# Paired values matmuls and an unrolled second attention, a stock score pass, and one transpose bank of every fourth pass copied by VectorE

## The chip, the core and the metric

The kernel runs on one core of a Trainium2 chip. The metric is the device time of one execution in microseconds (us). TensorE (PE) multiplies, VectorE (DVE), ScalarE (ACT) and GpSimd (POOL) work beside it, each on its own queue in program order, and they meet only at semaphores: an instruction that waits holds up all that stands behind it on its engine.

## The reference, cut to what matters

Two layers of gated cross attention with a feed-forward block behind each, on x of 4 x 256 x 256 and a context of 4 x 512 x 256. The change touches both attentions.

```python
# first attention: 16 heads of 16, all 1024 queries against all 2048 keys
q = _fq_sym(q * scale, axis=-1); k = _fq_sym(k, axis=-1); v = _fq_sym(v, axis=2)
attn = softmax(einsum('bhqd,bhkd->bhqk', q, k))
attn = _fq_unsigned(attn, axis=-1)          # rounded to 255 steps of the row's largest
out = einsum('bhqk,bhkd->bhqd', attn, v)
...
# second attention, for each of 4 batches: 16 query heads of 128, 4 key/value heads, 256 queries, 512 keys
q = _rmsnorm(q, qn_w); k = _rmsnorm(k, kn_w)
probs = softmax(einsum('bhsd,bhed->bhse', q, k) * scale + mask)
out = einsum('bhse,bhed->bhsd', probs, v)   # then out @ Wo
```

## The kernel before

The program is written engine by engine, so the order of each queue is the order of the calls, and every hand-over is a semaphore. It runs in stages: projections for the first attention, the first attention, the keys and values of the second, the output projection and feed-forward block of layer 0, the second attention, and the feed-forward block of layer 1.

**First attention.** There are 128 passes u, one for each of 8 query tiles (128 queries) and 16 heads h, u = 16 * tile + h. Of a pass:
- PE `scores` (L457) makes the 128 x 2048 scores in PSUM banks 0 and 1 (half 0) and 2 and 3 (half 1), two passes ahead of their use.
- DVE `least` (L1143), called for half 0 and for half 1, scales a half, writes it to `nS` (two buffers) and takes its minimum; half 1 carries on from the minimum of half 0. It is a custom operation with static operands, so `tile_consts` (L1151, L1152) copies each tile's scales into fixed places, and a one-column memset (L1041) stands ahead of each.
- POOL `exponent_bias` (L277) turns the minimum into a bias. ACT `exps` (L862) makes the exponentials as 16-bit integers in `e16`.
- PE `transposes` (L475) turns the 16 blocks of 128 x 128 into banks 4 and 5. ACT `evict` (L869) copies both banks to `PT` with one instruction. PE `values` (L487) multiplies them with the values. Banks 4 and 5 have no second copy, so the transposes of a pass wait for the eviction of the pass before.
- DVE `heads_out` (L1158 to L1163) scales and stores eight finished heads, twice a tile.

The queues run staggered. ACT's order is exps(u+1), evict(u). PE's is transposes(u), values(u-1), scores(u+3, half 0) once least(u+2, half 0) is done, scores(u+3, half 1) once least(u+2, half 1) is done. DVE's is least(u+2, half 0), least(u+2, half 1). Each engine loops over the tiles with 16 passes written out in the body.

**Second attention.** Head n = 16 * batch + h of the 64 has two units j = 2n and 2n + 1, its two halves of 128 queries. Of a head, PE makes the queries (`queries`, L637, two matmuls of 256 columns) and their squared sums (`query_squares`, L648). Of a unit it makes the scores (`scores1`, L658, 512 columns), transposes the probabilities (`p_columns`, L667), multiplies with the values (`values1`, L680, four matmuls of 128 columns) and projects (`project1`, L690, 256 columns). ACT copies the queries (L946, L947), makes the exponentials (L954), copies the transposed probabilities to `sP` (`p_copy`, L962) and the output to `oT1` (`o_copy`, L972). DVE turns squared sums into mean squares (L1316), scales and masks the scores (L1327), takes their maximum (L1330) and divides by the sum (L1335, L1336); between two units it puts a step of other work (`input_step`, `weight_step`, quantizing for the last block). POOL raises the mean squares to the power of -1/2 (L318) and copies the values of four heads from `v1` to a fixed buffer `vs` (L313), since PE's weight operand comes from a fixed address inside the loop.

PE and ACT loop over the four batches with 32 units in the body. DVE writes batch 0 out and loops over the other three. In all of them the batch is a register, and heads beyond the last one are computed for nothing at the end.

Of the kernel before, what the change touches and what calls it, by code (L numbers as in the profile page):

```python
# [5 lines left out]
def build_flamingo(nc, x_d, ctxT_d, mask_d, rows_d, cols_d, Wq0_d, Wkv0_d, Wp0_d, w1T_d, w3T_d, w2T_d,  # L6
# [30 lines left out]
    with ctx:  # L37
# [62 lines left out]
        nsq = view(take(NU + 10), [NU + 10])  # L100
        lnq = view(take(NU + 10), [NU + 10])
# [9 lines left out]
        k1T_flat = view(r1, [G1 * TK])  # L111

        v1 = view(r1 + 8192, [NK + SE // P, G1 * HD1])
# [33 lines left out]
        xqT = view(on_at, [NB + 1, NC, 2 * P])  # L147
# [4 lines left out]
        sP = view(w0 + 2048, [2, SE // P, P])  # L152
        qT1 = view(w0 + 3072, [4, 2 * P])
        qsq = view(w0 + 4096, [2, 2 * P])
        oT1 = view(w0 + 4608, [2, P])
        vs = view(w0 + 4864, [2, SE // P, P])
# [8 lines left out]
        def bank(k, dt=f32):  # L165
# [20 lines left out]
        sc_done, mx_a, nb_read, nb_ready, exp_done, tr_done, ev_done, pv_done, o_used, tile_seq = (  # L186
            sem(n) for n in ("sc_done", "mx_a", "nb_read", "nb_ready", "exp_done", "tr_done", "ev_done", "pv_done", "o_used", "tile_seq"))
# [7 lines left out]
        q_mm, q_T, q_ss, q_ms, q_r, v_ready = (sem(n) for n in ("q_mm", "q_T", "q_ss", "q_ms", "q_r", "v_ready"))  # L195
# [35 lines left out]
        def _(po):  # L231
# [19 lines left out]
            po.memset(st[:, 503:504], 0.0).then_inc(l_pv, 9)  # L251
            po.memset(st[:, 505:506], 0.0).then_inc(y_used, 2)
# [56 lines left out]
            def values(b, g):  # L309

                po.wait_ge(l_pv, NJ * b + 8 * g + 1)
                at = b * (SE // P) + (SE // P if g == G1 else 0)
                po.tensor_copy(vs[:, g % 2], v1[:, bass.ds(at, SE // P), (g % G1) * HD1:(g % G1 + 1) * HD1]).then_inc(v_ready, 1)  # L313

            def query_norm(b, h):
                po.wait_ge(q_ms, H1 * b + h + 1)
                k = 2 * (h % 4)
                po.tensor_tensor(st[:, 248 + k:250 + k], st[:, 240 + k:242 + k], st[:, 128:130], op=ALU.pow).then_inc(q_r, 1)  # L318

            po.wait_ge(v1_b, NK)  # L320
            po.wait_ge(k1_ev, NK)
            values(0, 0)
            for h in range(3):
                query_norm(0, h)
# [5 lines left out]
            def turn(b, first=False):  # L330
                for h in range(H1):
                    if h % 4 == 1:
                        values(b, h // 4 + 1)
                    if h == 1 and not first:
                        input_norm(b - 1)
                    query_norm(b, h + 3)

            turn(0, first=True)
            with po.Fori(1, NB) as b:
                turn(b)  # L340
# [11 lines left out]
        def _(pe):  # L352
# [116 lines left out]
            def transposes(u, h):  # L469

                pe.wait_ge(exp_done, u + 1)
                if not isinstance(u, int) or u > 0:
                    pe.wait_ge(ev_done, u)
                for kb in range(NK):
                    last = nc.tensor.transpose(bank(4 + kb // 8, f16)[:, kb % 8 * P:(kb % 8 + 1) * P],  # L475
                                               e16[:, h % 2, kb * P:(kb + 1) * P].bitcast(f16), idh)
                last.then_inc(tr_done, 1)

            def values(tile, u, h):

                half = h // 8
                pe.wait_ge(ev_done, u + 1)
                if h % 8 == 0:
# [10 lines left out]
            def step(tile, h, more=True):  # L494

                u = tile * H0 + h
                transposes(u, h)
# [131 lines left out]
            def queries(b, h):  # L629

                n = H1 * b + h
                if not isinstance(n, int) or n:

                    pe.wait_ge(q_ms, n)
                hw = h % H1
                for c in range(NC):
                    last = nc.tensor.matmul(bank(0)[:, 0:2 * P], Wq1[:, c, hw * HD1:(hw + 1) * HD1],  # L637
                                            xqT[:, bass.ds(b + h // H1, 1), c, :].rearrange("p a n -> p (a n)"),
# [3 lines left out]
            def query_squares(b, h):  # L642

                n = H1 * b + h
                pe.wait_ge(q_T, n + 1)
                for a in range(2):
                    at = 2 * P + a
                    last = nc.tensor.matmul(bank(0)[:, at:at + 1], qsq[:, h % 2, a * P:(a + 1) * P], ones[:, 0:1], start=True, stop=True)  # L648
                last.then_inc(q_ss, 1)

            def scores1(b, j):
                h, a = j // 2, j % 2
                n = NJ * b + j
                if a == 0:
                    pe.wait_ge(q_T, H1 * b + h + 1)
                if not isinstance(n, int) or n >= 2:
                    pe.wait_ge(l_s, n - 1)
                nc.tensor.matmul(bank(1 + j % 2), qT1[:, h % 4, a * P:(a + 1) * P],  # L658
                                 k1T_flat[:, bass.ds((b + h // H1) * SE + (h % H1) // 4 * TK, SE)], start=True, stop=True).then_inc(l_qk, 1)

            def p_columns(b, j):
                n = NJ * b + j
                pe.wait_ge(l_p, n + 1)
                if not isinstance(n, int) or n >= 2:
                    pe.wait_ge(l_pt, n - 1)
# [4 lines left out]
            def values1(b, j):  # L670
                n = NJ * b + j
                pe.wait_ge(l_pt, n + 1)
                if not isinstance(n, int) or n:

                    pe.wait_ge(l_o, n)
                g = j // 8
                if j % 8 == 0:
                    pe.wait_ge(v_ready, G1 * b + g + 1)
# [859 lines left out]
```

## Time and profile before

| What | us |
|---|---|
| median of 3 runs | 1240.77 |
| the runs | 1240.66 to 1242.03 |
| the profiled execution | 1239.35 |
| its span, first to last instruction | 1237.6 |

| Stage (us from the span's start) | what runs |
|---|---|
| 115 to 500 | first attention |
| 500 to 676 | keys and values of layer 1, feed-forward block of layer 0 |
| 676 to 1125 | second attention |
| 1125 to 1237 | feed-forward block of layer 1 |

The span is 1.75 us shorter than the execution's own time. Over the span PE is busy 82%, DVE 78%, ACT 62% and POOL 13%, but these are means over stages with different limits, so each stage is read by itself.

### The profile page before, as it was taken

To read this page: it belongs to the slowest core of one execution; us is meant where nothing else is said; L and a number is where in the kernel's file an instruction comes from. 1 tells how busy PE (TensorE), PEld (TensorE's weight loads), DVE (VectorE), ACT (ScalarE), POOL (GpSimd) and SP (SyncE) were. 2 spreads that over 40 slices of the span, in tenths; PEclk is the share of its full clock that TensorE was granted. 3 is DMA by queue.
4 is the path that set the end of the run, shared out by engine and by line. 5 is a ranking of instruction groups with operands and counts; after the bars stand their busy time and mean duration, and the time that the engine had idled before them with its cause. 6 is when DMAs were issued, how large, how long until landed. Compare 5 with 4: busy or idle time off the path is not lost.

```text
span 1237.6 us, 24722 instructions
## 1 busy us (share of the span) xinstructions
PE 1020.8 (82%) x8400; PEld 726.0 (59%) x8400; DVE 960.1 (78%) x2147; ACT 773.3 (62%) x1233; POOL 158.1 (13%) x289
## 2 busy tenths in 40 slices
PE   3575888888888887996987999999989989996453
PEld 2343555555555555443875688888878878884222
DVE  5967999999999999563443578888878877886996
ACT  0667999999999999342111566666656656664221
POOL 5510000000000000122000111111111111110111
PEclk8987999999999999897998999999999999998665
DMA  4400000000000000300003000000000000000000
GB/s 136 149 1 1 2 1 0 0 0 0 0 0 0 0 1 1 137 0 1 1 0 102 1 1 1 2 1 1 1 2 0 0 2 1 1 1 0 9 13 13
DMA packets 11428, 17.93 MB, mean 14 GB/s; under 512 B 608, under 2 KB 8032, under 8 KB 11104
## 3 DMA queue, kind: packets, MB, share of 16 engines
q1 hardware_dynamic: 7472, 11.27, 2.7%
q10 hardware_dynamic: 3888, 5.91, 1.4%
q8 instruction: 23, 0.38, 0.1%
q14 instruction: 45, 0.37, 0.1%
HBM read 16.14 MB, written 1.05 MB: 14 GB/s over the span
## 4 chain that ended last, share of the span: by engine, by line
issue 64%; PE 18%; POOL 6%; ACT 5%; DVE 4%; DMA 1%; POOLq 1%; ACTq 0%; DVEq 0%
PE PS L585 3%; PE PS L680 2%; PE PS L658 2%; POOL arena L318 2%; ACT arena L862 2%; POOL arena L277 1%; PE PS L529 1%; PE PS L637 1%; PE PS L535 1%; PE PS L594 1%; PE PS L667 1%; PE PS L690 1%; ACT arena L869 1%; ACT arena L794 1%; DVE arena L1143 1%
## 5 line engine op out<-in xcount | busy, mean ns | idle before, releaser
L1143 DVE CUSTOM_DVE_ANT_0 arena<-PS,arena 128x1024 f32<-128x1024 f32 x256 | 333.3, 1312 | 5.0
L862 ACT ACTIVATE arena<-arena 128x2048 int16<-128x2048 f32 x128 | 255.5, 1996 | 7.5 <-POOL arena L277 7.3
L457 PE MATMUL PS<-arena 128*128 128x512 bf16 x512 | 154.3, 386 | 31.6 <-DVE arena L1143 29.8
L475 PEld LDWEIGHTS PS<-arena 128*128 128x128 f16 x2048 | 119.0, 98 | 89.1 <-issue 82.3
L475 PE MATMUL PS<-arena 128*128 128x128 f16 x2048 | 137.0, 220 | 34.8 <-ACT arena L869 34.5
L680 PE MATMUL PS<-arena 128*128 128x128 f32 x1032 | 141.5, 280 | 0.0
L658 PE MATMUL PS<-arena 128*128 (+1 forms) x262 | 136.5, 603 | 0.0
L680 PEld LDWEIGHTS PS<-arena 128*128 128x128 f32 x1032 | 130.8, 192 | 3.8 <-ACT arena L962 0.2
L869 ACT ACTIVATE arena<-PS 128x1024 int32<-128x1024 int32 x128 | 129.2, 1009 | 2.5 <-PE PS L475 2.5
L972 ACT ACTIVATE arena<-PS,arena 128x128 f32<-128x128 f32 x129 | 47.4, 367 | 92.2 <-PE PS L680 89.3
L1327 DVE SCALAR_TENSOR_TENSOR arena<-PS,arena 128x512 f32<-128x512 f32 x131 | 97.4, 743 | 1.8 <-POOL arena L318 0.8
L318 POOL TENSOR_TENSOR arena<-arena 128x2 f32<-128x2 f32 x67 | 46.6, 696 | 391.1 <-DVE arena L1316 391.1
L954 ACT ACTIVATE arena<-arena 128x512 f32<-128x512 f32 x131 | 93.8, 716 | 3.5 <-DVE arena L1330 3.2
L1330 DVE TENSOR_REDUCE arena<-arena 128x1 f32<-128x512 f32 x131 | 89.9, 686 | 4.5
L962 ACT ACTIVATE arena<-PS 128x512 f32<-128x512 f32 x130 | 77.6, 597 | 15.6 <-PE PS L667 7.2
L667 PE MATMUL PS<-arena 128*128 128x128 f32 x520 | 78.8, 274 | 9.8 <-DVE arena L1336 9.8
L457 PEld LDWEIGHTS PS<-arena 128*128 (+1 forms) x512 | 30.4, 97 | 95.9 <-DVE arena L1143 92.0
L690 PE MATMUL PS<-arena 128*128 128x256 f32 x256 | 77.2, 384 | 0.0
L277 POOL TENSOR_TENSOR arena<-arena 128x1 f32<-128x1 f32 x128 | 24.2, 189 | 396.6 <-DVE arena L1143 396.6
L1335 DVE RECIPROCAL arena<-arena 128x1 f32<-128x1 f32 x130 | 21.2, 163 | 66.9 <-ACT arena L954 65.8
L637 PEld LDWEIGHTS PS<-arena 128*128 128x128 f32 x268 | 51.8, 194 | 36.2 <-issue 30.9
L637 PE MATMUL PS<-arena 128*128 (+1 forms) x268 | 70.9, 388 | 0.9 <-ACT arena L910 0.7
(176 smaller groups left out, 1630.4 us busy)
## 6 DMA issues: line engine op xcount, KB each, us to landing
arena<-in_ctxT SPq DMA_DIRECT2D x4, 512.0 KB, 10.6
arena<-in_Wq SPq DMA_DIRECT2D x1, 2048.0 KB, 7.9
arena<-in_Wo SPq DMA_DIRECT2D x1, 2048.0 KB, 13.3
arena<-in_x ACTq DMA_DIRECT2D x1, 1024.0 KB, 9.7
arena<-in_Wg SPq DMA_DIRECT2D x1, 1024.0 KB, 5.7
arena<-in_Wu SPq DMA_DIRECT2D x1, 1024.0 KB, 8.2
arena<-in_Wd SPq DMA_DIRECT2D x1, 1024.0 KB, 10.1
out<-arena SPq DMA_DIRECT2D x8, 128.0 KB, 1.7
```

Of the source, the lines that this page charges most:

```text
L457: last = nc.tensor.matmul(bank(2 * half + n), QT[:, bass.ds(u, 1), :].rearrange("p a b -> p (a b)"), kT[:, (h % H0) // 2, half * 1024 + n ...
L475: last = nc.tensor.transpose(bank(4 + kb // 8, f16)[:, kb % 8 * P:(kb % 8 + 1) * P], e16[:, h % 2, kb * P:(kb + 1) * P].bitcast(f16), idh)
L637: last = nc.tensor.matmul(bank(0)[:, 0:2 * P], Wq1[:, c, hw * HD1:(hw + 1) * HD1], xqT[:, bass.ds(b + h // H1, 1), c, :].rearrange("p a n ...
L658: nc.tensor.matmul(bank(1 + j % 2), qT1[:, h % 4, a * P:(a + 1) * P], k1T_flat[:, bass.ds((b + h // H1) * SE + (h % H1) // 4 * TK, SE)], s ...
L667: last = nc.tensor.transpose(bank(3 + j % 2)[:, k * P:(k + 1) * P], sE[:, j % 2, k * P:(k + 1) * P], idf)
L680: last = nc.tensor.matmul(bank(5)[:, 0:P], vs[:, g % 2, k, :], sP[:, j % 2, k, :], start=(k == 0), stop=(k == SE // P - 1))
L862: nc.scalar.activation(e16[:, h % 2, :], nS[:, h % 2, :], ACT.Exp, bias=nb1[:, h % 2:h % 2 + 1], scale=-1.0, accum_out=sA[:, bass.ds(u, 1) ...
L869: nc.scalar.activation(PT32[:, h % 2, :], PS[:, 4:6, :].rearrange("p a b -> p (a b)").bitcast(i32), ACT.Copy).then_inc(ev_done, 1)
L954: nc.scalar.activation(sE[:, j % 2, :], sS[:, j % 2, :], ACT.Exp, bias=st[:, 260 + j % 4:261 + j % 4], accum_out=st[:, 264 + j % 4:265 + j ...
L1143: V.tensor_tensor_reduce(out=nS[:, h % 2, half * 1024:(half + 1) * 1024], in0=PS[:, 2 * half:2 * half + 2, :].rearrange("p a b -> p (a b)" ...
L1327: V.scalar_tensor_tensor(out=sS[:, j % 2, :], in0=bank(1 + j % 2), scalar=st[:, k:k + 1], in1=mask[:, a, :], op0=ALU.mult, op1=ALU.add).th ...
L1330: V.tensor_reduce(st[:, 260 + j % 4:261 + j % 4], sS[:, j % 2, :], AX.X, ALU.max, negate=True).then_inc(l_nb, 1)
```

## The change

**First attention.** `least` becomes a plain `tensor_scalar` that multiplies by the scale of pass u, read from `nsq` at a register's address, and takes the minimum along the way. The memset, `tile_consts` and the table of shifts are gone. In each pass with h a multiple of 4, `evict` on ACT copies bank 4 alone (512 words in place of 1024), and DVE copies bank 5 with a semaphore of its own, `ev_dve`. On DVE that copy stands between the two halves of `least` for the pass two further on, and it waits for the transposes of its own pass. PE waits for `ev_dve` ahead of the values of that pass and of the transposes of the next.

**Second attention.** All heads are written out on PE, ACT, DVE and POOL, with constants for registers, and nothing is computed beyond the last head. The values of both units of a head are multiplied together: four matmuls of 256 columns in place of eight of 128. Their weights come straight from `v1`, so the copies to `vs` are gone from POOL. `o_copy` copies 256 columns once a head. `sP` holds a whole head, in two buffers. The calls on PE and ACT stand in another order.

The diff, cut to its core:

```diff
-            def transposes(u, h):
+            def transposes(tile, u, h):
                 pe.wait_ge(exp_done, u + 1)
...
                     pe.wait_ge(ev_done, u)
+                if h % 4 == 1:
+                    pe.wait_ge(ev_dve, 4 * tile + h // 4 + 1)
...
                 pe.wait_ge(ev_done, u + 1)
+                if h % 4 == 0:
+                    pe.wait_ge(ev_dve, 4 * tile + h // 4 + 1)
...
-                nc.scalar.activation(PT32[:, h % 2, :], PS[:, 4:6, :].rearrange("p a b -> p (a b)").bitcast(i32),
+                n = 1 if h % 4 == 0 else 2
+                nc.scalar.activation(PT32[:, h % 2, 0:512 * n], PS[:, 4:4 + n, :].rearrange("p a b -> p (a b)").bitcast(i32),
                                      ACT.Copy).then_inc(ev_done, 1)
...
-                on_its_own()
-                V.tensor_tensor_reduce(out=nS[:, h % 2, half * 1024:(half + 1) * 1024],
-                                       in0=PS[:, 2 * half:2 * half + 2, :].rearrange("p a b -> p (a b)"),
-                                       in1=tile_shift[:, h:h + 1].to_broadcast([P, 1024]), scale=tile_scale[:, h:h + 1],
-                                       scalar=a if half else 3.0e38, op0=ALU.add, op1=ALU.min,
-                                       accum_out=nb0[:, h % 2:h % 2 + 1] if half else a).then_inc(nb_read if half else mx_a, 1)
+                V.tensor_scalar(nS[:, h % 2, half * 1024:(half + 1) * 1024], PS[:, 2 * half:2 * half + 2, :].rearrange("p a b -> p (a b)"),
+                                nsq[:, bass.ds(u, 1)], a if half else None, op0=ALU.mult, op1=ALU.min,
+                                accum_out=nb0[:, h % 2:h % 2 + 1] if half else a).then_inc(nb_read if half else mx_a, 1)
...
+                if more:
                     least(u + 2, h + 2, 0)
+                if h % 4 == 0:
+                    dve.wait_ge(tr_done, u + 1)
+                    dve.wait_ge(pv_done, u + 1)
+                    V.tensor_copy(PT32[:, h % 2, 512:1024], bank(5, i32)).then_inc(ev_dve, 1)
+                if more:
                     least(u + 2, h + 2, 1)
...
+            def values1(n):
+                pe.wait_ge(l_pt, 2 * n + 2)
...
-                    last = nc.tensor.matmul(bank(5)[:, 0:P], vs[:, g % 2, k, :], sP[:, j % 2, k, :],
+                    last = nc.tensor.matmul(bank(5)[:, 0:2 * P], v1[:, b * (SE // P) + k, g * HD1:(g + 1) * HD1], sP[n % 2][:, k, :],
                                             start=(k == 0), stop=(k == SE // P - 1))
...
-            with pe.Fori(0, NB) as b:
-                for j in range(NJ):
-                    scores1(b, j + 3)
-                    if j % 2 == 0:
-                        queries(b, j // 2 + 3)
-                    else:
-                        query_squares(b, j // 2 + 3)
-                    values1(b, j + 1)
-                    p_columns(b, j + 2)
-                    project1(b, j)
+            for n in range(NH):
+                scores1(2 * n + 3)
+                queries(n + 3)
+                values1(n)
+                p_columns(2 * n + 2)
+                scores1(2 * n + 4)
+                query_squares(n + 3)
+                p_columns(2 * n + 3)
+                project1(n)
...
-            with act.Fori(0, NB) as b:
-                for j in range(NJ):
-                    if j % 2 == 0:
-                        query_copies(b, j // 2 + 3)
-                    o_copy(b, j + 1)
-                    p_copy(b, j + 2)
-                    exps1(b, j + 3)
+            for n in range(NH):
+                query_copies(n + 3)
+                exps1(2 * n + 3)
+                o_copy(n)
+                p_copy(2 * n + 2)
+                exps1(2 * n + 4)
+                p_copy(2 * n + 3)
```

On DVE the order of a unit stays: a step of other work, the division for unit u+2, the mean squares at every second unit, then scaling and maximum for unit u+3.

DVE in the first attention, one pass inside the tile loop, before (the two rows L1143 are the custom operation and the reading of its accumulator; L1137 and L1139 set registers for waits):

```order
L1137 ISA
L1041 MEMSET arena 128x1 [waits exp_done,sc_done]
L1143 ISA arena<-PS,arena 128x1024
L1143 ISA arena 128x1
L1137 REGISTER_ALU
L1139 REGISTER_ALU [waits sc_done]
L1041 MEMSET arena 128x1 [waits mx_a]
```

Now, in a pass with h a multiple of 4 (L1133 is the plain pass over a half, L1165 the copy of bank 5):

```order
L1133 ISA [waits exp_done,sc_done]
L1133 TENSOR_SCALAR arena<-PS,arena 128x1024
L1165 COPY arena<-PS 128x512 [waits pv_done,tr_done]
L1128 REGISTER_ALU
L1130 REGISTER_ALU [waits sc_done]
L1133 TENSOR_SCALAR arena<-PS,arena 128x1024 [waits mx_a]
```

The copy has come in between half 0 and half 1, with a wait for PE's transposes that half 1 now stands behind.

PE in the second attention, one head in the steady part, before (L658 scores, L637 queries, L680 values, L667 transposed probabilities, L690 projection, L648 squared sums):

```order
L658 MATMUL PS<-arena 128x512
L637 MATMUL PS<-arena 128x256 x2
L680 MATMUL PS<-arena 128x128 x4
L663 REGISTER_ALU
L667 MATMUL PS<-arena 128x128 x4
L690 MATMUL PS<-arena 128x256
L658 MATMUL PS<-arena 128x512
L645 REGISTER_ALU
L648 MATMUL PS<-arena 128x1 x2
L680 MATMUL PS<-arena 128x128 x4
```

Now one head (L647 scores, L624 queries, L668 values, L657 transposed probabilities, L635 squared sums, L679 projection):

```order
L647 MATMUL PS<-arena 128x512
L624 MATMUL PS<-arena 128x256 x2
L668 MATMUL PS<-arena 128x256 x4
L657 MATMUL PS<-arena 128x128 x4
L647 MATMUL PS<-arena 128x512
L635 MATMUL PS<-arena 128x1 x2
L657 MATMUL PS<-arena 128x128 x4
L679 MATMUL PS<-arena 128x256 x2
```

The values of a head stand together, both projections come last, and the second scores and the squared sums lie between the two groups of transposes.

## Rows read from the trace of the kernel before

**Rows 1.** Two stages: us, busy us (instructions) of each engine, granted clock, DMA.

```profile
115.00:500.00 385.00, 318.47 (x4592) 200.00 (x4592) 352.52 (x845) 375.01 (x386) 24.25 (x128) 0.98 0.00 0
...
676.00:1125.00 449.00, 436.69 (x2621) 356.06 (x2622) 346.19 (x799) 273.63 (x656) 57.59 (x86) 0.98 0.01 5
```

**Rows 2.** Timeline, an ordinary pass: start, us, engine line op, operands, count, [idle <-releaser].

```profile
166.73 1.00 ACT L869 ACTIVATE arena<-PS 128x1024 int32<-128x1024 int32 x1
...
167.63 1.99 ACT L862 ACTIVATE arena<-arena 128x2048 int16<-128x2048 f32 x1
...
167.87 1.05 PE L475 MATMUL PS<-arena 128*128 128x128 f16 x16 [0.27 <-ACT arena L869]
...
168.33 1.34 DVE L1143 CUSTOM_DVE_ANT_0 arena<-PS,arena 128x1024 f32<-128x1024 f32 x1
...
170.52 1.99 ACT L862 ACTIVATE arena<-arena 128x2048 int16<-128x2048 f32 x1
```

**Rows 3.** Timeline, DVE and ACT across the end of a tile.

```profile
172.49 0.17 DVE L1158 TENSOR_SCALAR arena<-arena 128x8 f32 x1
...
173.80 1.28 DVE L1143 CUSTOM_DVE_ANT_0 arena<-PS,arena 128x1024 f32<-128x1024 f32 x1
...
175.14 1.34 DVE L1143 CUSTOM_DVE_ANT_0 arena<-PS,arena 128x1024 f32<-128x1024 f32 x1
...
176.88 2.00 ACT L862 ACTIVATE arena<-arena 128x2048 int16<-128x2048 f32 x1 [0.47 <-POOL arena L277]
```

**Rows 4.** Groups by line and shape: busy us, mean ns of one, idle before.

```profile
L862 ACT ACTIVATE arena<-arena 128x2048 int16<-128x2048 f32 x128 | 255.5, 1996 | 7.5 <-POOL arena L277 7.3
...
L1475 DVE SCALAR_TENSOR_TENSOR arena<-PS,arena 128x1024 f32<-128x1024 f32 x8 | 9.8, 1224 | 0.3
...
L1366 DVE TENSOR_SCALAR arena<-arena 128x1024 f32<-128x1024 f32 x8 | 5.6, 694 | 0.3
...
L1063 DVE TENSOR_TENSOR arena<-PS,arena 128x512 f32<-128x512 f32 x8 | 5.5, 690 | 1.2 <-DVE arena L1074 0.5
```

**Rows 5.** Timeline, one head of the second attention in the steady part.

```profile
838.21 1.03 PE L637 MATMUL PS<-arena 128*128 x4
...
839.07 1.05 PE L680 MATMUL PS<-arena 128*128 128x128 f32 x8
...
839.96 0.60 PE L667 MATMUL PS<-arena 128*128 128x128 f32 x4
...
840.40 0.60 PE L690 MATMUL PS<-arena 128*128 128x256 f32 x2
...
840.60 0.60 ACT L962 ACTIVATE arena<-PS 128x512 f32<-128x512 f32 x1
...
840.83 1.02 PE L658 MATMUL PS<-arena 128*128 x2
...
841.69 0.50 PE L648 MATMUL PS<-arena 128*128 128x1 f32 x4
...
842.05 1.14 PE L680 MATMUL PS<-arena 128*128 128x128 f32 x8
...
842.66 0.74 DVE L1327 SCALAR_TENSOR_TENSOR arena<-PS,arena 128x512 f32<-128x512 f32 x1
...
843.44 0.69 DVE L1330 TENSOR_REDUCE arena<-arena 128x1 f32<-128x512 f32 x1
...
844.16 0.72 ACT L954 ACTIVATE arena<-arena 128x512 f32<-128x512 f32 x1
...
844.75 1.03 PE L637 MATMUL PS<-arena 128*128 x4
```

**Rows 6.** Timeline, the end of the second batch.

```profile
902.41 0.60 PE L690 MATMUL PS<-arena 128*128 128x256 f32 x2
...
907.27 0.06 DVE L1041 MEMSET arena<- 128x1 f32 x1 [3.23 <-issue]
...
914.15 0.60 PE L690 MATMUL PS<-arena 128*128 128x256 f32 x2
```

More of the change, by code:

```diff
@@ L328, in input_norm @@
                 po.tensor_tensor(st[:, 232:234], st[:, 230:232], st[:, 128:130], op=ALU.pow).then_inc(f_rstd, 1)
[L330 to L340, printed above, removed]
+            for n in range(3):
+                query_norm(n)
+            for n in range(NB * H1):
+                if n % H1 == 1 and n > H1:
+                    input_norm(n // H1 - 1)
+                if n + 3 < NB * H1:
+                    query_norm(n + 3)
             input_norm(NB - 1)
@@ L717, in _, with project1 @@
-            pe.wait_ge(l_o, NB * NJ + 1)
-            pe.wait_ge(l_pt, NB * NJ + 2)
-            pe.wait_ge(l_s, NB * NJ + 3)
-            pe.wait_ge(q_T, NB * H1 + 3)
-            pe.wait_ge(q_ms, NB * H1 + 3)
-            pe.wait_ge(y_used, 2 + 2 * NB)
+            def project1(n):
+                b, h = n // H1, n % H1
+                pe.wait_ge(l_o, n + 1)
+                if h == 0 and b:
+                    pe.wait_ge(y_used, 2 * b)
+                for a in range(2):
+                    nc.tensor.matmul(bank(6 + a)[:, 0:D], oT1[:, n % 2, a * P:(a + 1) * P], Wo1[:, h, :],
+                                     start=(h == 0), stop=(h == H1 - 1)).then_inc(l_wo, 1)
@@ L949, in exps1 @@
-            def exps1(b, j):
-                n = NJ * b + j
-                act.wait_ge(l_nb, n + 1)
-                if not isinstance(n, int) or n >= 2:
-                    act.wait_ge(l_tp, n - 1)
+                bias = bq1[:, n % H1:n % H1 + 1]
+                nc.scalar.activation(qT1[:, n % 4, :], src, ACT.Identity, bias=bias)
+                nc.scalar.activation(qsq[:, n % 2, :], src, ACT.Square, bias=bias).then_inc(q_T, 1)
+            def exps1(j):
+                if j >= NU1:
+                    return
+                act.wait_ge(l_nb, j + 1)
+                if j >= 2:
+                    act.wait_ge(l_tp, j - 1)
@@ new lines, in o_copy @@
+            def o_copy(n):
+                act.wait_ge(l_pv, n + 1)
+                if n >= 2:
+                    act.wait_ge(l_wo, 2 * (n - 1))
+                g = n % H1 // 4
+                nc.scalar.activation(oT1[:, n % 2, :], bank(5)[:, 0:2 * P], ACT.Identity,
+                                     bias=bv1[:, g:g + 1]).then_inc(l_o, 1)
+            query_copies(0)
+            query_copies(1)
+            exps1(0)
+            query_copies(2)
+            exps1(1)
+            p_copy(0)
```

299 lines of the change are left out of this document (125 added, 174 removed).

## The prediction

> **What bounds the kernel now.** I read the stages first, then one period of each stage that the change touches, row by row.
>
> In the first attention ACT is the bound: it is busy 375.0 of 385 us [rows 1], and its 128 exponentials waited only 7.5 us in all [rows 4]. One ordinary pass shows the circle [rows 2]. The exponentials of pass u+1 start at 167.63, as soon as the eviction of pass u-1 (166.73, 1.00 long) makes room on ACT; the next ones start at 170.52. A pass is 2.89 us: 1.99 of exponentials, 0.90 of eviction. PE's transposes of pass u start at 167.87, 0.24 us after ACT is through with the eviction, and end 1.29 after the exponentials' start. DVE began half 1 of pass u+2 at 168.33. From such a start it takes 1.74 us, over POOL, to exponentials that wait for it (175.14 to 176.88 [rows 3]). So pass u+2 was ready at 170.07 and ACT came at 170.52: DVE has 0.45 us to spare, no more. At the end of a tile that spare is used up: heads are stored and the loop turns, 1.31 us from 172.49 to 173.80, and ACT idles 0.47 [rows 3].
>
> In the second attention PE is the bound: busy 436.7 of 449 us [rows 1]. A head lasts 6.54 us (838.21 to 844.75), and PE's starts follow each other without a hole [rows 5]: queries 0.86, values of a unit 0.89, transposes 0.44, projection 0.43, scores 0.86, squared sums 0.36. DVE and ACT have slack there, because the order leaves a whole unit between the steps of a chain. One thing breaks the rhythm: at the end of batch 2 the same projection comes 11.74 us later in place of 6.54, and DVE had stood 3.23 us with nothing to wait for but its own instructions, at the return of its loop [rows 6]. It happens at two batch ends of three; DVE's first batch is written out, and its end costs next to nothing.
>
> **The change, part by part.**
>
> *The bank that DVE copies.* ACT's eviction becomes shorter in 32 of 128 passes. ACT copies 512 words from PSUM in 0.60 [rows 5] where it took 1.00 [rows 2], so 0.40 each, 13 us if ACT stayed the bound. It does not in those passes. The copy stands on DVE between the halves of pass u+2 and waits for the transposes of pass u, which cannot start before ACT has evicted pass u-1. Counted from the start of exponentials u+1: transposes done at 1.29 [rows 2]; hand-over to DVE 0.05 (ACT to PE takes 0.14, DVE to ACT 0.03 [rows 2, 5]); the copy 0.60. The copy has no row of its own. The nearest is a DVE operation on 512 words of PSUM, 0.69 [rows 4], and the next one starts about 0.09 before its end is shown. Then half 1 and POOL, 1.74. The exponentials of u+2 can start 3.68 after those of u+1, not 2.89, and not 2.49 as the shorter eviction would allow. What is queued behind the wait is half 1, and behind it POOL's bias, ACT's exponentials and PE's next scores. Price: 0.79 x 32 = **+25 us**. The 13 us are lost, since ACT waits anyway. The three passes between are not slowed: the halves of the next pass start at 3.24 and 4.54 and its exponentials could start at 6.28, before ACT comes at 6.57. A late pass does not loosen the next copy either, because the transposes' start hangs on the eviction and not on DVE.
>
> *The end of a tile.* A copy pass comes right ahead of it (h = 16), so DVE arrives with no spare: half 1 at 1.94, heads stored from 3.24, halves of the next pass at 4.55 and 5.85, exponentials at 7.59. That is 3.91 after the ones before, against 2.89 + 0.47 now: 0.55 x 7 = **+4 us**. At h = 9, the other time heads are stored, one ordinary pass lies between; I take nothing there (0 to 3).
>
> *The plain score pass.* I price it like the custom one, 1.28 and 1.34 [rows 3]. The rows bound it: from below an operation with one tensor on 1024 words of PSUM, 1.22 [rows 4]; from above 1.40, if a scalar that is read at a register's address adds another 0.06, the step from 1.28 to 1.34 that half 1 has over half 0 [rows 3]. The same operation on 1024 words of SBUF takes 0.69 [rows 4], but the scores lie in PSUM. The memset and the scale tables that go lie on DVE only, in time that it has: nothing.
>
> The Trainium skill, "VectorE: DVE Perf Modes", speaks against a gain here too: in § Why PSUM operands drop a tier, fp32 from PSUM runs at one element a cycle, and its cycle table gives 120 cycles plus one per element at 0.96 GHz. The rows agree: 1.22 from PSUM, 0.69 from SBUF [rows 4]. By that page I estimate 1.19 for a half and 0.66 for the copy; a copy pass would then last 3.50, and the whole sum would come out some 7 us lower.
>
> *Second attention.* PE's own work on a head becomes queries 0.86, values 4 x 0.43 = 1.72 (a matmul of 256 columns is half of the queries' 0.86), transposes 0.88, scores 1.72, squared sums 0.36, projections 0.86: 6.40, or 0.14 less. The columns streamed through PE are the same; pairing saves only the gaps between short matmuls. But the new order closes a chain. From the start of a head's values: 1.72 + 0.44 + 0.86 to the squared sums at 3.02, their end at 3.52, hand-over and mean square some 0.13, scaling 0.78 to the maximum, 0.72 from there to the exponentials at 5.15, 0.72 to ACT's copy of the transposed probabilities, 0.60, and 0.14 to PE: the next head's values at 6.61 [rows 2, 5]. ACT has that copy behind those exponentials, and DVE has that scaling behind the mean square, so neither can run ahead. The later of 6.40 and 6.61 decides: 61 x 0.07 = **+4 us**. The chain could also be shorter than PE's work (6.40, -9 us), or 0.15 longer at its five hand-overs (+13).
>
> *Written-out batches.* The two long ends go: 11.74 - 6.54 = 5.2 each [rows 6], -10.4. At three ends DVE still waits for the last projection and stores two tiles ahead of its next unit; I give back 0.6 each. **-8.6 us** (-10.4 to -5).
>
> *Values copied on POOL.* POOL is busy 57.6 of 449 us [rows 1], and values(0, 0) is early: nothing. Heads that were computed for nothing ran inside the last heads' time: nothing.
>
> Sum: 25 + 4 + 4 - 8.6 = +24.4. The profiled execution took 1239.35, the median of the runs 1240.77, 1.4 more; so 1263.8 and 1265.2. I say **1265**.
>
> **The rivals.**
>
> *PE's own work decides in the second attention.* For it: PE is the bound now, and five hand-overs of 0.03 to 0.14 are guesses. Against: the chain sums to 0.21 more. Then -9 in place of +4: 1252. It decides once the chain is below 6.40.
>
> *The plain pass is much faster and the copy is hidden.* If a half from PSUM took the 0.69 it takes from SBUF, half 1 would need 1.09 to the exponentials and a copy pass 3.03, +4.5 us over all, and the 7 x 0.47 at the tile ends would go. With the second attention this gives 1237, and with PE deciding there 1224. If the copy cost nothing at all, ACT's 13 us would come back, and 1220 would be the floor. Against: no row of DVE on PSUM is below 1.22 for 1024 words of fp32.
>
> *PE falls to its lower clock in copy passes.* PE waits there over a microsecond with its second half of scores, 32 times. At 1.2 GHz in place of 2.4 the transposes' 1.05 would up to double, inside the circle: as much as 32 x 1.05 = +34 us, 1299. Against: the granted clock is 0.98 over the stage, in which PE already idles 66 of 385 us [rows 1]. It decides if the clock falls in most copy passes.
>
> *The written-out code starves an engine.* If fetching stalled DVE as the loop's return did, once a batch or more often, the 8.6 us would not come: 1274. Against: DVE's first batch is written out now and keeps the beat.
>
> **How the numbers follow.** Forecast 0.64, PE deciding 0.16, starved 0.07 (inside the forecast's own range), lower clock 0.05, fast pass 0.08. The forecast's own bounds: with 1.22 for a half and a copy at 0.45, a copy pass is 3.41 and the first attention +18; with 1.40 and 0.78 it is 3.92 and +37. The second attention lies between -19 and +8. Together 1240 to 1286 if every bound fell on the same side; 1248 to 1281 holds the forecast, PE deciding and the starved case, and leaves out the fast pass, the lower clock and the corners. What differs by under 0.2% (2.5 us) a measurement of this kernel can hardly tell from no change. Faster 0.07 (most of the fast pass), within 0.04, slower 0.89.
>
> **What would show it.** In every fourth pass of the first attention ACT's exponentials should wait about 1.2 us for POOL, with starts 3.7 apart, and 2.9 in the others; DVE's copy should wait for PE's transposes, and the plain pass should last 1.2 to 1.4. If those exponentials do not wait, the first step is wrong, and with it the sign. In the second attention a head should last 6.4 to 6.7, PE's values waiting a little for ACT's copy of the probabilities, and no hole of 3 us on DVE at the batch ends. If a head lasts 6.4 with PE dense, the chain was too long; if it lasts 6.8, DVE's other work got into it.

## The result, and the profile after

| | before | after |
|---|---|---|
| median of 4 runs | 1240.72 us | 1259.48 us |
| the runs | 1240.36 to 1242.03 | 1255.68 to 1262.65 |
| span of the profiled run | 1237.6 | 1257.5 |

The changed kernel takes 1.0148 times as long, with a 95% interval of 1.0119 to 1.0177. The forecast was 1265 us, with a range of 1248 to 1281. One of the five executions of the kernel of run 6 below took 2479.76 us, twice the others; nothing explains it, and it is left out of that run's ratio. The span of the changed kernel is 19.9 us longer, and three parts make that up:

| Part | before | after | measured | forecast |
|---|---|---|---|---|
| first attention (start of the first to start of the last exponentials) | 374.0 | 403.5 | +29.5 | +29 |
| second attention (first queries to end of last projection) | 446.9 | 438.5 | -8.4 | -4.6 |
| the rest | 416.7 | 415.5 | -1.2 | 0 |

First the groups by line of the changed kernel (busy us, mean ns of one, idle before and its releaser):

```profile
L1133 DVE TENSOR_SCALAR_CACHE_REDUCE arena<-PS,arena 128x1024 f32<-128x1024 f32 x256 | 332.5, 1312 | 24.7 <-PE PS L437 12.8
L849 ACT ACTIVATE arena<-arena 128x2048 int16<-128x2048 f32 x128 | 255.8, 1998 | 48.3 <-POOL arena L272 48.2
...
L668 PE MATMUL PS<-arena 128*128 128x256 f32 x512 | 127.0, 391 | 1.5 <-ACT arena L956 1.5
L857 ACT ACTIVATE arena<-PS 128x1024 int32<-128x1024 int32 (+1 forms) x128 | 115.4, 901 | 1.7 <-PE PS L457 1.7
```

L849 is the line of the exponentials that was L862. They waited 7.5 us over all their 128 passes [rows 4] and now wait 48.3, all for POOL's bias, which stands behind DVE's half 1. The evictions, now L857, take 115.4 us in place of 129.2. So the change took 13.8 us of work off ACT and put 40.8 us of waiting there. The plain pass L1133 takes 1312 ns in the mean, the same as the custom one did to the nanosecond. The same two groups before:

```profile
L1143 DVE CUSTOM_DVE_ANT_0 arena<-PS,arena 128x1024 f32<-128x1024 f32 x256 | 333.3, 1312 | 5.0
...
L869 ACT ACTIVATE arena<-PS 128x1024 int32<-128x1024 int32 x128 | 129.2, 1009 | 2.5 <-PE PS L475 2.5
```

One copy pass and the ordinary one behind it, from the timeline (columns as in [rows 2]):

```profile
188.65 2.00 ACT L849 ACTIVATE arena<-arena 128x2048 int16<-128x2048 f32 x1
188.90 1.05 PE L457 MATMUL PS<-arena 128*128 128x128 f16 x16 [0.38 <-ACT arena L857]
...
189.99 0.69 DVE L1165 COPY arena<-PS 128x512 int32<-128x512 int32 x1 [0.62 <-PE PS L457]
...
190.60 1.34 DVE L1133 TENSOR_SCALAR_CACHE_REDUCE arena<-PS,arena 128x1024 f32<-128x1024 f32 x1
190.64 0.59 ACT L857 ACTIVATE arena<-PS 128x512 int32<-128x512 int32 x1
...
192.02 0.19 POOL L272 TENSOR_TENSOR arena<-arena 128x1 f32<-128x1 f32 x1 [3.89 <-DVE arena L1133]
192.34 2.00 ACT L849 ACTIVATE arena<-arena 128x2048 int16<-128x2048 f32 x1 [1.11 <-POOL arena L272]
...
195.24 1.99 ACT L849 ACTIVATE arena<-arena 128x2048 int16<-128x2048 f32 x1
```

Read it from the first exponentials on. DVE's copy waits 0.62 for PE's transposes, and half 1 starts 1.95 after those exponentials (forecast 1.94). ACT is through with its short eviction at 191.2, then idles 1.11 for POOL. The next exponentials start 3.69 after the ones before (forecast 3.68), and the pass behind takes 2.90 again. The shorter eviction ends in the wait.

The end of a tile, as in [rows 3]:

```profile
229.32 0.17 DVE L1141 TENSOR_SCALAR arena<-arena 128x8 f32 x1
...
229.88 2.00 ACT L849 ACTIVATE arena<-arena 128x2048 int16<-128x2048 f32 x1 [1.19 <-POOL arena L272]
...
230.65 1.28 DVE L1133 TENSOR_SCALAR_CACHE_REDUCE arena<-PS,arena 128x1024 f32<-128x1024 f32 x1 [0.49 <-issue]
...
233.73 2.01 ACT L849 ACTIVATE arena<-arena 128x2048 int16<-128x2048 f32 x1 [0.84 <-POOL arena L272]
```

DVE comes late out of the copy pass and stores its heads from 229.32. So a second wait follows on the first, and the exponentials start 3.85 apart (forecast 3.91).

The stages, as in [rows 1]:

```profile
115.00:529.00 414.00, 311.44 (x4538) 201.58 (x4600) 362.61 (x591) 363.71 (x387) 24.51 (x128) 0.99 0.00 0
705.00:1145.00 440.00, 429.98 (x2053) 319.25 (x2054) 346.95 (x784) 243.65 (x576) 46.62 (x67) 0.99 0.01 5
```

In the first attention ACT is busy 364 of 414 us and no longer full, and neither is DVE. The bound is a circle through both. The granted clock is 0.99 in both stages, so PE did not fall to its lower level in the copy passes.

One head of the second attention, as in [rows 5] (L668 values, L635 squared sums, L1295 mean squares, L1308 scaling, L1311 maximum, L946 exponentials, L956 ACT's copy of the probabilities):

```profile
810.11 1.99 PE L668 MATMUL PS<-arena 128*128 128x256 f32 x8
...
813.24 0.50 PE L635 MATMUL PS<-arena 128*128 128x1 f32 x4
...
813.78 0.16 DVE L1295 TENSOR_SCALAR arena<-PS 128x2 f32<-128x2 f32 x1 [0.40 <-PE PS L635]
813.89 0.75 DVE L1308 SCALAR_TENSOR_TENSOR arena<-PS,arena 128x512 f32<-128x512 f32 x1
...
814.67 0.69 DVE L1311 TENSOR_REDUCE arena<-arena 128x1 f32<-128x512 f32 x1
...
815.39 0.72 ACT L946 ACTIVATE arena<-arena 128x512 f32<-128x512 f32 x1 [1.95 <-DVE arena L1311]
...
816.12 0.58 ACT L956 ACTIVATE arena<-PS 128x512 f32<-128x512 f32 x1
...
816.75 1.99 PE L668 MATMUL PS<-arena 128*128 128x256 f32 x8
```

This is the chain that the forecast drew: values, squared sums 3.13 later, mean square, scaling, maximum, exponentials at 5.28, the copy at 6.01, the next values at 6.64 (forecast 3.02, 5.15, 5.87 and 6.61). DVE waits 0.40 for the squared sums while the scores of the next unit lie ready.

The last four pairs of projections:

```profile
1126.37 1.03 PE L679 MATMUL PS<-arena 128*128 128x256 f32 x4
1132.86 1.03 PE L679 MATMUL PS<-arena 128*128 128x256 f32 x4
1139.05 1.03 PE L679 MATMUL PS<-arena 128*128 128x256 f32 x4
1142.46 1.13 PE L679 MATMUL PS<-arena 128*128 128x256 f32 x4 [0.56 <-ACT arena L965]
```

They come 6.49, 6.19 and 3.41 apart. The kernel before kept its 6.55 to the end: its last projections start at 1109.23, 1115.78 and 1122.33.

### The profile page after: what moved, and what is told of

It is laid out like the page before. It is cut to its first block, busy times and chain, and to the rows that moved or that the text cites. A ratio compares the mean times of both kernels' runs of the same rounds, so it can differ in the third digit from the quotient of the medians.

```text
span 1257.5 us, 22174 instructions
## 1 busy us (share of the span) xinstructions
PE 1010.9 (80%) x7778; PEld 694.4 (55%) x7842; DVE 969.7 (77%) x1875; ACT 732.1 (58%) x1154; POOL 146.5 (12%) x267
## 4 chain that ended last, share of the span: by engine, by line
issue 43%; PE 43%; DVE 5%; ACT 4%; POOL 4%; DMA 1%; POOLq 0%; ACTq 0%; DVEq 0%
PE PS L668 9%; PE PS L647 8%; PE PS L657 5%; PE PS L624 4%; PE PS L679 4%; PE PS L569 3%; PE PS L578 2%; PE PS L635 2%; POOL arena L272 2%; PE PS L513 1%; PE PS L519 1%; ACT arena L781 1%; DVE arena L1133 1%; ACT arena L849 1%; DMA arena<-in_x 1%
## 5 line engine op out<-in xcount | busy, mean ns | idle before, releaser
L1133 DVE TENSOR_SCALAR_CACHE_REDUCE arena<-PS,arena 128x1024 f32<-128x1024 f32 x256 | 332.5, 1312 | 24.7 <-PE PS L437 12.8
L849 ACT ACTIVATE arena<-arena 128x2048 int16<-128x2048 f32 x128 | 255.8, 1998 | 48.3 <-POOL arena L272 48.2
L437 PE MATMUL PS<-arena 128*128 128x512 bf16 x449 | 141.4, 386 | 74.1 <-DVE arena L1133 67.4
L946 ACT ACTIVATE arena<-arena 128x512 f32<-128x512 f32 x128 | 92.7, 724 | 171.7 <-DVE arena L1311 171.7
L647 PE MATMUL PS<-arena 128*128 128x512 f32 x256 | 131.9, 597 | 0.0
L668 PE MATMUL PS<-arena 128*128 128x256 f32 x512 | 127.0, 391 | 1.5 <-ACT arena L956 1.5
L857 ACT ACTIVATE arena<-PS 128x1024 int32<-128x1024 int32 (+1 forms) x128 | 115.4, 901 | 1.7 <-PE PS L457 1.7
L668 PEld LDWEIGHTS PS<-arena 128*128 128x128 f32 x512 | 92.4, 189 | 31.5 <-ACT arena L956 21.2
L1308 DVE SCALAR_TENSOR_TENSOR arena<-PS,arena 128x512 f32<-128x512 f32 x128 | 95.8, 748 | 1.8 <-POOL arena L307 0.8
L1311 DVE TENSOR_REDUCE arena<-arena 128x1 f32<-128x512 f32 x128 | 87.8, 686 | 4.4
L657 PE MATMUL PS<-arena 128*128 128x128 f32 x512 | 79.3, 277 | 5.5 <-DVE arena L1318 5.4
L956 ACT ACTIVATE arena<-PS 128x512 f32<-128x512 f32 x128 | 74.4, 581 | 1.6 <-PE PS L657 1.6
L272 POOL TENSOR_TENSOR arena<-arena 128x1 f32<-128x1 f32 x128 | 24.5, 191 | 426.3 <-DVE arena L1133 426.3
L657 PEld LDWEIGHTS PS<-arena 128*128 128x128 f32 x512 | 63.6, 150 | 14.6 <-DVE arena L1318 8.0
L471 PE MATMUL PS<-arena 128*128 128x16 bf16 x2048 | 70.2, 169 | 0.7 <-ACT arena L857 0.7
L624 PEld LDWEIGHTS PS<-arena 128*128 128x128 f32 x256 | 49.5, 194 | 34.6 <-issue 29.4
L624 PE MATMUL PS<-arena 128*128 128x256 f32 x256 | 67.8, 388 | 0.9 <-ACT arena L898 0.7
L679 PE MATMUL PS<-arena 128*128 128x256 f32 x256 | 66.0, 380 | 0.6 <-ACT arena L965 0.6
## 6 DMA issues: line engine op xcount, KB each, us to landing
arena<-in_ctxT SPq DMA_DIRECT2D x4, 512.0 KB, 10.2
```

Source lines behind the costliest of these rows:

```text
L437: last = nc.tensor.matmul(bank(2 * half + n), QT[:, bass.ds(u, 1), :].rearrange("p a b -> p (a b)"), kT[:, (h % H0) // 2, half * 1024 + n ...
L624: last = nc.tensor.matmul(bank(0)[:, 0:2 * P], Wq1[:, c, h * HD1:(h + 1) * HD1], xqT[:, b, c, :], start=(c == 0), stop=(c == NC - 1))
L647: nc.tensor.matmul(bank(1 + a), qT1[:, n % 4, a * P:(a + 1) * P], k1T[:, g, b * SE:(b + 1) * SE], start=True, stop=True).then_inc(l_qk, 1)
L657: last = nc.tensor.transpose(bank(3 + j % 2)[:, k * P:(k + 1) * P], sE[:, j % 2, k * P:(k + 1) * P], idf)
L668: last = nc.tensor.matmul(bank(5)[:, 0:2 * P], v1[:, b * (SE // P) + k, g * HD1:(g + 1) * HD1], sP[n % 2][:, k, :], start=(k == 0), stop=( ...
L679: nc.tensor.matmul(bank(6 + a)[:, 0:D], oT1[:, n % 2, a * P:(a + 1) * P], Wo1[:, h, :], start=(h == 0), stop=(h == H1 - 1)).then_inc(l_wo, 1)
```

## The experiments

The theory has two parts. In the first attention the place of DVE's copy costs the 29 us: half 1 stands behind a wait for transposes. In the second, writing the batches out gains, and the chain over the squared sums takes some of that back. The rivals are a price of the plain score pass, DVE's load in itself, and PE's own work on paired values.

All eight runs (us; each ratio is to the kernel before as measured beside that run, with a 95% interval). The kernel before took 1240.72 beside the changed one, 1238.06 beside runs 1 to 4 and 1239.39 beside the others, so between these groups the ratios and the times of the stages are compared, and not the medians:

| Kernel | median | ratio | first attention | second attention | a head |
|---|---|---|---|---|---|
| before | 1240.72 | | 374.0 | 446.9 | 6.55 |
| after | 1259.48 | 1.0148 (1.0119 to 1.0177) | 403.5 | 438.5 | 6.63 |
| 1: after, ACT evicts all | 1227.38 | 0.9919 (0.9900 to 0.9937) | 373.3 | 437.9 | 6.63 |
| 2: after, copy behind half 1 | 1235.34 | 0.9977 (0.9964 to 0.9990) | 379.0 | 438.4 | 6.63 |
| 3: after, mean squares late | 1251.31 | 1.0102 (1.0069 to 1.0134) | 403.3 | 430.0 | 6.45 |
| 4: before, with DVE's copy | 1275.96 | 1.0312 (1.0280 to 1.0344) | 410.6 | 448.3 | 6.55 |
| 5: 4, with the tables later | 1270.14 | 1.0253 (1.0226 to 1.0281) | 403.0 | 447.1 | 6.55 |
| 6: before, second attention of after | 1229.90 | 0.9928 (0.9902 to 0.9953) | 374.1 | 438.3 | 6.63 |
| 7: after, values unpaired | 1250.69 | 1.0105 (1.0067 to 1.0142) | 403.0 | 430.9 | 6.55 |
| 8: edits of 1 and 3 | 1221.50 | 0.9860 (0.9835 to 0.9885) | 374.0 | 430.0 | 6.45 |

**1. No copy on DVE.**

```diff
-                n = 1 if h % 4 == 0 else 2
+                n = 2
...
-                if h % 4 == 0:
-                    dve.wait_ge(tr_done, u + 1)
-                    dve.wait_ge(pv_done, u + 1)
-                    V.tensor_copy(PT32[:, h % 2, 512:1024], bank(5, i32)).then_inc(ev_dve, 1)
```

> The changed kernel, but ACT evicts both banks in every pass and DVE copies none. Theory (the copy's place on DVE costs the first attention its 29.5 us): passes of 2.89 throughout with a tile end of 3.36, first to last exponentials 374 us as before, a sum of 1228 to 1232. Rival (the plain score pass, or its scale at a register's address, carries a part of the cost): the first attention stays above 378 us and the sum above 1235.

Measured: 1227.38 us, first attention 373.3, passes of 2.89. The exponentials wait 8.5 us in all, against 48.3 with the copy. So the copy carries the cost, and the plain pass none.

**2. The copy behind half 1.**

```diff
                 if more:
                     least(u + 2, h + 2, 0)
+                if more:
+                    least(u + 2, h + 2, 1)
                 if h % 4 == 0:
                     dve.wait_ge(tr_done, u + 1)
                     dve.wait_ge(pv_done, u + 1)
                     V.tensor_copy(PT32[:, h % 2, 512:1024], bank(5, i32)).then_inc(ev_dve, 1)
-                if more:
-                    least(u + 2, h + 2, 1)
```

> The changed kernel with DVE's copy of the bank moved behind half 1 of the same pass; the work of every engine is unchanged. Theory (it is the place between the halves that costs, because half 1 waits there for the transposes): the pass after a copy starts its exponentials 2.5 to 3.1 us after the ones before, first attention 370 to 378 us, sum 1226 to 1234. Rival (DVE has no room for 0.69 more in a fourth of the passes, wherever it stands): first attention 395 us or more, sum 1250 to 1260.

Measured: 1235.34 us, first attention 379.0. With the same work in another place the first attention takes 24.5 us less, so the place costs most; both numbers lie 1 us over the theory's range. Its timeline shows what remains:

```profile
183.92 1.99 ACT L849 ACTIVATE arena<-arena 128x2048 int16<-128x2048 f32 x1
...
185.91 0.58 ACT L857 ACTIVATE arena<-PS 128x512 int32<-128x512 int32 x1
...
185.95 0.69 DVE L1167 COPY arena<-PS 128x512 int32<-128x512 int32 x1
...
186.42 2.00 ACT L849 ACTIVATE arena<-arena 128x2048 int16<-128x2048 f32 x1
186.55 1.27 DVE L1133 TENSOR_SCALAR_CACHE_REDUCE arena<-PS,arena 128x1024 f32<-128x1024 f32 x1
...
187.87 1.34 DVE L1133 TENSOR_SCALAR_CACHE_REDUCE arena<-PS,arena 128x1024 f32<-128x1024 f32 x1
...
189.61 2.00 ACT L849 ACTIVATE arena<-arena 128x2048 int16<-128x2048 f32 x1 [0.19 <-POOL arena L272]
```

The same stretch of an ordinary pass in run 1, from the exponentials to DVE's half 0:

```profile
182.24 1.99 ACT L845 ACTIVATE arena<-arena 128x2048 int16<-128x2048 f32 x1
...
184.56 1.28 DVE L1129 TENSOR_SCALAR_CACHE_REDUCE arena<-PS,arena 128x1024 f32<-128x1024 f32 x1 [0.21 <-PE PS L437]
```

The copy waits for nothing here, and the exponentials at 186.42 start 2.50 after the ones before: ACT's 0.4 is there. But DVE's half 0 behind the copy starts 2.63 after the exponentials at 183.92, where run 1 has 2.32. So 0.31 of the copy's 0.60 delays DVE, and the rest falls into time in which DVE had waited for PE's scores. The exponentials behind it come 3.19 later, and two passes take 5.69 in place of 5.78: 0.40 won and 0.31 lost. DVE had 0.45 to spare against ACT's long eviction and next to nothing against the short one. At the tile ends it costs more: 2.57 and 4.45 us, against 2.89 and 3.55 in run 1; the pass after the heads of h = 9 takes 3.51 against 3.12. That is 0.58 x 7 + 0.39 x 8 = 7 us lost and some 2 won. Without a copy the first attention is still 5.7 us shorter, and the kernel 8.

**3. Mean squares behind the maximum.**

```diff
+                    softmax_max(u + 3)
                     if j % 2 == 1:
                         mean_squares(u // 2 + 3)
-                    softmax_max(u + 3)
```

> The changed kernel with DVE's two mean squares of a head put behind scaling and maximum of the same unit in place of ahead of them. Theory (a head lasts 6.63 us because the chain runs over the squared sums, and DVE's scaling stands behind the mean squares): the wait goes, a head lasts 6.40 to 6.46, PE is dense, sum 10 to 14 us less: 1246 to 1250. Rival (PE's own work, or its gaps between matmuls, is the 6.63): a head stays at 6.60 or more, sum 1257 to 1262.

Measured: a head of 6.45, second attention 8.5 us shorter. The timeline of a head:

```profile
807.78 1.89 PE L668 MATMUL PS<-arena 128*128 128x256 f32 x8
...
810.80 0.50 PE L635 MATMUL PS<-arena 128*128 128x1 f32 x4
811.01 0.75 DVE L1308 SCALAR_TENSOR_TENSOR arena<-PS,arena 128x512 f32<-128x512 f32 x1 [0.32 <-PE PS L647]
...
812.39 0.15 DVE L1295 TENSOR_SCALAR arena<-PS 128x2 f32<-128x2 f32 x1
...
812.51 0.72 ACT L946 ACTIVATE arena<-arena 128x512 f32<-128x512 f32 x1 [1.77 <-DVE arena L1311]
...
814.23 1.89 PE L668 MATMUL PS<-arena 128*128 128x256 f32 x8
```

Scaling now waits for PE's scores alone and starts 0.21 after the squared sums, not 0.65. The exponentials come 4.73 after the values in place of 5.28, and PE is dense at 6.45: that is its own work, which the forecast put at 6.40. So the chain was the bound of a head. The gain is less than the 10 to 14 expected, because the batch ends got 0.8 us longer each (6.84 + 7.39, against 6.97 + 6.45). The trace of the first of them points to POOL:

```profile
832.35 0.70 POOL L307 TENSOR_TENSOR arena<-arena 128x2 f32<-128x2 f32 x1 [6.14 <-DVE arena L1295]
...
833.02 0.70 POOL L312 TENSOR_TENSOR arena<-arena 128x2 f32<-128x2 f32 x1
...
833.75 0.74 DVE L1388 TENSOR_SCALAR arena<-arena 128x256 f32<-128x256 f32 x2 [1.48 <-POOL arena L312]
```

POOL gets the mean squares later, its power for the finished rows (L312) stands behind them, and DVE waits 1.48 for that one ahead of its next division. In the changed kernel it does not wait there. No run changes this alone.

**4. The copy alone, in the kernel before.**

```diff
                 if not last_tile or h + 2 < H0:
                     least(u + 2, h + 2, 0)
+                    if h % 4 == 0:
+                        bank_copy(u, h)
                     least(u + 2, h + 2, 1)
```

(with the same short eviction and waits for `ev_dve` as in the change; `bank_copy` is its copy of bank 5)

> The kernel before with one part of the change alone: DVE copies bank 5 between the halves in every fourth pass; the custom score pass and the second attention stay. Theory (the copy alone is the cost, the kind of score pass is nothing): copy passes 3.7 us, first attention 403 us, sum 1268 to 1272. Rival (the plain pass is a part of the cost): first attention under 400 us, sum under 1265.

Measured: 1275.96, first attention 410.6. Both were wrong: it is 36.6 us more, not 29.5 and not less. Copy passes take 3.70, as the theory said, but the pass behind those at h = 4 and h = 12 takes 3.42 in place of 2.91. Its timeline:

```profile
191.21 1.34 DVE L1148 CUSTOM_DVE_ANT_0 arena<-PS,arena 128x1024 f32<-128x1024 f32 x1
...
192.71 0.17 DVE L1156 TENSOR_SCALAR arena<-arena 128x9 f32 x1 [0.15 <-DVE arena L1148]
...
192.84 0.17 DVE L1157 TENSOR_SCALAR arena<-arena 128x9 f32 x1
192.95 2.00 ACT L866 ACTIVATE arena<-arena 128x2048 int16<-128x2048 f32 x1 [1.13 <-POOL arena L277]
...
193.30 1.28 DVE L1148 CUSTOM_DVE_ANT_0 arena<-PS,arena 128x1024 f32<-128x1024 f32 x1
...
196.38 2.00 ACT L866 ACTIVATE arena<-arena 128x2048 int16<-128x2048 f32 x1 [0.42 <-POOL arena L277]
```

L1156 and L1157 fill the tile's scale tables, which the custom pass needs. They stand right behind half 1 of a copy pass, where DVE has no time left: from 192.71 to 193.30 the next half 0 is late, and ACT waits a second time. The changed kernel has no such tables, since its plain pass reads the scale at the pass's address.

**5. The tables two passes later**, to test that reading.

```diff
-                if h == 4:
+                if h == 6:
                     dve.wait_ge(nb_read, u + 3)
                     tile_consts(tile * H0 + 10, 10, 9)
-                if h == 12 and not last_tile:
+                if h == 14 and not last_tile:
```

(the waits for the tables move along by two passes)

> The kernel before with DVE's copy, as in the run of that kind, but with the two calls that fill the tile's scale tables moved from the passes h = 4 and h = 12, where the copy stands, to h = 6 and h = 14. In the run with the copy alone the pass after these took 3.42 us in place of 2.90. Theory (the tables cost 0.5 us only because the copy has used up DVE's spare time in that very pass): the passes of 3.42 become 2.9 to 3.1, first attention 402 to 405 us, sum 6 to 8 us less. Rival (the tables cost 0.5 us wherever they stand, once there is a copy in the tile): the long pass moves with them, first attention 409 us or more.

Measured: 1270.14, first attention 403.0, 7.6 us less than in run 4. The passes of 3.42 are 2.91. The pass behind the tables now takes 2.98, but the copy pass that follows takes 3.61 (3.68 at a tile's end) in place of 3.70 (3.77). So two instructions of 0.17 cost 0.1 us in the kernel before, 0.5 behind a copy pass, and next to nothing two passes on.

**6. The second attention alone.** The kernel before, with all edits of the change from its second attention and none from its first.

> The kernel before with the changed second attention alone: paired values, all heads written out, the new order; the first attention keeps its custom score pass and no bank is copied by DVE. Theory (the second attention gives 8 us by itself, and the plain pass nothing): second attention 438 to 439 us from the first queries to the last projection, where the kernel before has 447; first attention 374 us; 7 to 10 us less than the kernel before, and within 3 us of the changed kernel without DVE's copy. Rival (the plain pass has a share in the gain of that kernel): this one is over 4 us longer than that one.

Measured: 1229.90, 0.9928 of the kernel before, second attention 438.3, first 374.1. Against run 1, which has the plain pass as well, it is 2.5 us longer. The kernel before was 1.3 longer beside it as well, and the first attention holds 0.8: in run 1 the passes of 2.99 with the tables are gone, and the passes with stored heads are 0.12 longer.

**7. Values unpaired, still written out.**

```diff
-            for n in range(NH):
-                scores1(2 * n + 3)
-                queries(n + 3)
-                values1(n)
-                p_columns(2 * n + 2)
-                scores1(2 * n + 4)
-                query_squares(n + 3)
-                p_columns(2 * n + 3)
-                project1(n)
+            for j in range(NU1):
+                scores1(j + 3)
+                if j % 2 == 0:
+                    queries(j // 2 + 3)
+                else:
+                    query_squares(j // 2 + 3)
+                values1(j + 1)
+                p_columns(j + 2)
+                project1(j)
```

(with `values1` on 128 columns, and ACT's calls in the order of the kernel before)

> The changed kernel with the values of the second attention multiplied unit by unit again (eight matmuls of 128 columns a head) and with the order of calls of the kernel before, all of it still written out. Theory (writing the batches out brought the gain, and pairing with its new order gave some of it back over a chain of 6.63 us): a head lasts 6.55 us, the batch ends stay short, second attention 433 to 436 us, 3 to 5 us less than the changed kernel. Rival (pairing is what brings the gain): a head lasts 6.7 us or more, second attention 442 us or more, sum 1262 or more.

Measured: 1250.69, second attention 430.9, 7.6 us less than with pairing and more than the theory's 3 to 5. A head takes 6.55, and the batch ends too: no long pass at all, where the paired order has 6.97 and 6.45. Writing the heads out, with nothing computed beyond the last one, gains 446.9 - 430.9 = 16.0 us by itself: 10.7 at the batch ends, and 5.3 at the last three heads, whose periods are 5.86, 6.03 and 2.47 in place of 6.55 each (from the second projection of a head to that of the next). Pairing with its order gives half of it back.

**8. No copy, and the mean squares late.** The diffs of 1 and 3 together.

> The changed kernel without DVE's copy and with the mean squares behind scaling and maximum: the two edits that each took time away. Theory (they lie in stages that don't touch each other, so they add): first attention 373 us, a head of 6.45 us, second attention 430 us, sum 1217 to 1221, 1.5% below the kernel before. Rival (one uses up what the other gives): 1223 or more.

Measured: 1221.50, half a microsecond over what was expected, first attention 374.0 and second 430.0. The two edits add, and this version beats both kernels: 0.9860 of the kernel before.

## Why the prediction came close, and where it missed

**Copy passes.** The forecast gave 3.68 us. Of the 32, 21 take 3.68 or 3.69, six at the end of a tile 3.76 or 3.77, the four around the last tile 3.59 or 3.60, and the very first 4.98. Run 1 shows that without the copy all but the first (3.25) are 2.89. The reading behind it, that half 1 is queued behind a wait for transposes that themselves wait for ACT, is shown by run 2, where only the place differs.

By the cycle table of "VectorE: DVE Perf Modes" in the Trainium skill, § The TRN2 errata, 1.19 was estimated for a half, 0.66 for the copy and 3.50 for a copy pass. The rows say 1.28 and 1.34, 0.69, and 3.69: these estimates are short by 0.03 to 0.19, and the measured rows decide. By "VectorE: DVE Perf Modes" in the Trainium skill, § Why PSUM operands drop a tier, fp32 out of PSUM gets no fast mode. The rows agree in direction: 1.28 and 1.34 from PSUM, where 1024 words of SBUF took 0.69 [rows 4].

**Tile ends.** 3.84 to 3.89 (3.54 at the last) for the forecast's 3.91. The price was 0.55; with the extra 0.08 of the passes at h = 16 it is 0.42 + 0.08 = 0.50.

**h = 9: "I take nothing there (0 to 3)".** Too low, though inside its bounds: 3.10 to 3.22, the first time 3.47, where it was 3.00, in all 1.8 us. **"The memset and the scale tables that go lie on DVE only, in time that it has: nothing"** failed the other way. The passes with the tables took 2.99 before and take 2.91 now, some 1.4 us won, and runs 4 and 5 show that where they stood they would have cost 7.6 us beside the copy: the time that DVE "has" was the 0.45 the copy had just used up. That these two misses cancel in the sum is luck.

**The plain pass at nothing** is right (runs 1 and 6). **"If the copy cost nothing at all, ACT's 13 us would come back, and 1220 would be the floor"** was not tested as it stands, since every copy on DVE takes DVE's time. Run 2 comes nearest: the copy waits for nothing there, and 0.09 of each 0.40 comes back. The rival did not count that the shorter eviction uses up DVE's spare 0.45, and that the copy's time on DVE then shows. Nor is 1220 the floor of its own sums: with PE deciding in the second attention as well they give 13 us less.

**Heads of the second attention.** 6.63 for 6.61. The +4 is 60 x 0.084 = +5.0 (6.634 against 6.550), and 0.4 at three heads of 6.84 to 6.98. Run 3 shows that the chain decides and that PE's own work would be 6.45, so the rival of PE deciding falls.

**Batch ends: -8.6.** The six periods around them took 50.0 us before and 40.3 now, -9.8, or -10.2 with 6.63 for an ordinary period. This term was 1.6 too small: 0.6 was given back at each end, and 0.16 is what an end still costs (6.97 + 6.45 against twice 6.63).

**"Heads that were computed for nothing ran inside the last heads' time: nothing"** is the step that failed. The last three periods are 6.49, 6.19 and 3.41 where they were 6.55 each: 3.6 us gained. In the kernel before, PE is busy without a gap from 1099.61 to its last projection, so what it computed for heads beyond the last took time of the bound. By [rows 5] that work comes to an estimated 8.0 us: scores of three units, queries and squared sums of three heads, transposes of two units and values of one. Only a part of it came back, 3.6 here and 5.3 in run 7, because PE, with this work gone, waits for the last heads' chain. In the changed kernel PE's values of heads 61 and 62 (the last is 63) show it:

```profile
1129.04 1.99 PE L668 MATMUL PS<-arena 128*128 128x256 f32 x8 [0.78 <-ACT arena L956]
...
1135.23 1.99 PE L668 MATMUL PS<-arena 128*128 128x256 f32 x8 [0.48 <-ACT arena L956]
```

So +5.4 - 10.2 - 3.6 = -8.4, as measured, in place of -4.6.

The rest of the program is 1.2 us shorter, and the profiled run lay 0.2 us from the median, not 1.4. These two are smaller than the spread of the runs. With the 3.8 us of the second attention they put the result 5.5 us under the forecast.

## What to carry to other kernels

Work that was taken off the bounding engine gained nothing here, since it landed behind a wait on the engine that feeds it: look at what stands behind the new wait, and count the circle through both engines, not the busy time of one. Slack is used once: what was nearly free beside 0.45 us of spare time costs once something else has taken that time. When a chain goes round several engines, look for the link that another link doesn't need (here a mean square ahead of a scaling); moving one call was worth 8.5 us, as much as the whole of the rewritten stage.

## What had not been expected of the hardware

The custom operation and the plain `tensor_scalar` with a minimum along the way take the same time on 1024 words of PSUM, 1312 ns in the mean of 256, with an accumulator reading of 0.08 each, and a scale read at a register's address costs nothing more.

The runs of some kernels differ along with the mean granted clock of the run. The changed kernel took 1255.68 us at 0.937, 1259.28 and 1259.68 at 0.930, and 1262.65 at 0.928; the kernel of run 4 took 1272.40 and 1273.28 at 0.938 and 0.936, and 1278.64 and 1278.93 at 0.928. The four of run 8, at 0.926 to 0.930, lie within 0.4 us. Of each kernel one execution has a trace, so where two executions of one kernel part is not shown. Between kernels it is: in all ten traces the clock of the first attention is 0.99, while the stretch between the two attentions, which the runs leave as it was, takes 176.8 and 177.2 us in runs 4 and 7, at 0.94, and 179.8 to 181.7 in the others, at 0.91 or 0.92.
